# Attention steps written out one after another, with the next group's row maxima spread over twelve batches

### What does this kernel compute?

```
qkv = layernorm(x) @ w_qkv + b_qkv            # q, k, v: (2, 1024, 16, 32)
scores = einsum("bqhd,bkhd->bhqk", q, k) / 32
scores = where(key <= query, scores + slope[head] * (key - query), lowest)
attn = softmax(scores)                        # over the keys
out = einsum("bhqk,bkhd->bqhd", attn, v) @ w_proj + b_proj
x = x + layernorm(out)                        # then 8 experts, two for each token
```

### What was edited?

- The loop over steps is gone on every engine; all eight steps are written out, with constant thresholds.
- The maxima of a group take twelve batches: batches 9 to 11 of one step (1, 2 and 3 units) and batches 0 to 8 of the next (3 in each, 2 in the last). For group 1 five are made ahead of all scores and the other 27 in batches 0 to 8 of step 1.
- The units of a head come in another order: blocks 7, 3, 6, 2, 5, 1, 4, 0 instead of 7, 0, 6, 1, 5, 2, 4, 3.
- The transposed shifts go to the last 128 columns of bank 2, behind the second score pair of batch 9 (before: bank 0, ahead of that pair). The second unit of the next group waits for them to be read.
- Queries and keys are loaded once the exponentials of the pair that they replace are done; only the values wait for its value products. The sums have a semaphore for each pair, and reciprocals one of their own. Sums are inverted one batch later.
- The slopes of all groups come in one transfer at the start.

```
-MAX_UNITS = [(h, i) for h in range(4) for k in range(QT // 2) for i in (QT - 1 - k, k)]
+MAX_UNITS = [(h, i) for h in range(4) for k in range(QT // 2) for i in (QT - 1 - k, QT // 2 - 1 - k)]
-MAX_PER_BATCH = [3, 4, 3, 4, 4, 4, 3, 4, 3, 0, 0, 0]
-SHIFT_AT = MAX_BY + 1
+EARLY = 5
+SHIFT_AHEAD = 3
+MAX_PER_BATCH = [1, 2, 3, 3, 3, 3, 3, 3, 3, 3, 3, 2]
+def spread_maxima():
+    at = [[] for _ in range(STEPS * BATCHES)]
+    for it in range(1, STEPS):
+        end = it * BATCHES - SHIFT_AHEAD
+        first, u, counts = end - BATCHES, 0, MAX_PER_BATCH
+        if it == 1:
+            n, u = end, EARLY
+            first, counts = 0, [(NM - u + n - 1 - k) // n for k in range(n)]
+        for g, count in zip(range(first, end), counts):
+            at[g] += [(it, k) for k in range(u, u + count)]
+            u += count
+    return at
-INVERT_AT = 4
+INVERT_AT = 5
+SHIFT_BANK, SHIFT_COLS = 2, slice(3 * P, 4 * P)
+SHIFT_CLEAR = 1
+MAX_AT = spread_maxima()
+SHIFT_AT = {it * BATCHES - SHIFT_AHEAD: it for it in range(1, STEPS)}
...
+            sp.dma_start(slp[:, :, :], slp_in.rearrange("g p h -> p g h")).then_inc(b_tab, 16)
...
-                    sp.wait_ge(b_pv, (it - 2) * NS + (pair + 1) * NS // 2)
-                if pair == 0 and not (isinstance(it, int) and it < 2):
-                    load_slopes(it, par)
+                if it >= 2:
+                    sp.wait_ge(b_exp, 2 * ((it - 2) * NS + (pair + 1) * NS // 2))
...
+                if it >= 2:
+                    sp.wait_ge(b_pv, (it - 2) * NS + (pair + 1) * NS // 2)
+                if it:
+                    load_values(it, pair)
...
+            load_pair(2, 0)
+            store_pair(0, 0)
+            store_rows(1)
+            for it in range(1, STEPS - 2):
+                load_pair(it + 1, 1)
+                store_pair(it - 1, 1)
+                store_recips(it - 1)
+                load_pair(it + 2, 0)
+                store_pair(it, 0)
+                store_rows(it + 1)
...
                     act.wait_ge(att_stored[g // 2], 16 * it)
-                    if g == 0:
-                        act.wait_ge(sums_moved, 16 * (5 * it - 1))
+                    act.wait_ge(sums_in[g // 2], 32 * it)
...
+                if u == SHIFT_CLEAR and it:
                     pe.wait_ge(b_shlo, it)
...
+            def pe_batch(g):
+                it, b = divmod(g, BATCHES)
+                units = MAX_AT[g]
+                if it == STEPS - 1 and b in PROJ_AT:
+                    project_first(PROJ_AT.index(b))
+                for at in units[0:1]:
+                    max_scores(*at)
+                if b == 0:
+                    pe.wait_ge(b_rows, 32 * (it + 1))
+                    pe.wait_ge(b_rows_init, min(it + 1, 2))
+                scores_of(it, 2 * b)
+                for at in units[1:2]:
+                    max_scores(*at)
+                scores_of(it, 2 * b + 1)
+                if g in SHIFT_AT:
+                    transpose_shifts(SHIFT_AT[g])
+                for at in units[2:]:
+                    max_scores(*at)
+                if b == 1:
+                    pe.wait_ge(b_vin[it % 2], 32 * (it // 2 + 1))
+                    pe.wait_ge(b_init, 1)
+                if g:
+                    of, last = divmod(g - 1, BATCHES)
+                    for v in (2 * last, 2 * last + 1):
+                        values_of(of, v)
             transpose_shifts(0)
+            for u in range(EARLY):
+                max_scores(1, u)
+            for g in range(STEPS * BATCHES):
+                pe_batch(g)
```

More of the change, by code:

```diff
@@ L256, in build @@
         pos_b = place(ctx, "pos_b", [P, 16], F32)
-        slp = [place(ctx, f"slp{n}", [P, 4], F32) for n in range(2)]
+        slp = place(ctx, "slp", [P, GROUPS, 4], F32)
         key_bias = [place(ctx, f"key_bias{n}", [P, 4, 8], F32) for n in range(2)]
@@ L449, in build @@
         b_raw = sem("b_raw")
-        sums_moved = sem("sums_moved")
+        sums_in = [sem(f"sums_in{pair}") for pair in range(2)]
+        recs_out = sem("recs_out")
         b_rec = sem("b_rec")
@@ L585, in store_pair @@
                 sp.wait_ge(b_raw, 4 * it + 2 * pair + 2)
-                if pair == 0 and not (isinstance(it, int) and it == 0):
+                if pair == 0 and it:
                     sp.wait_ge(b_rec, it)
@@ L845, in _ @@
             pool.wait_ge(b_rows_init, 2)
-            with pool.Fori(1, STEPS // 2) as n:
-                tables(2 * n, 0, n)
-                tables(2 * n + 1, 1, n)
+            for it in range(2, STEPS):
+                tables(it)
             def normalise_heads(c):
@@ L967, in shift_rows @@
                 act.wait_ge(b_shT, it + 1)
-                if not (isinstance(it, int) and it == 0):
+                if it:
                     act.wait_ge(b_rows, 32 * it)
-                act.copy(shift_hi[:, :], ps[0:4 * QT, 0, 0:P]).then_inc(b_shhi, 1)
+                act.copy(shift_hi[:, :], ps[0:4 * QT, SHIFT_BANK, SHIFT_COLS]).then_inc(b_shhi, 1)
             def root(n):
@@ L1001, in _ @@
                 act.wait_ge(v_stored[s], 16 * CHUNKS)
-            act_step(1, 1)
-            with act.Fori(1, STEPS // 2) as n:
-                act_step(2 * n, 0)
-                act_step(2 * n + 1, 1)
-            act_step(STEPS, 0, maxima=False)
+            for it in range(STEPS):
+                act_step(it)
             copy_out(STEPS - 1, 3)
@@ L1158, in row_max @@
                     dve.wait_ge(b_alibi, it * 4 + h + 1)
-                if u == 0 and not (isinstance(it, int) and it == 0):
+                if u == 0 and it:
                     dve.wait_ge(b_shift, it)
@@ L1166, in row_max, with shifts @@
                     rowmax[:, h, i:i + 1]).then_inc(b_max, 1)
-            def shifts(it, par):
+            def shifts(it):
                 dve.wait_ge(b_max, it * NM + NM)
-                if not (isinstance(it, int) and it == 0):
+                if it:
                     dve.wait_ge(b_shT, it)
@@ L1642, in values_of @@
                 width = CH * (qc + 1) - q0
-                if j == 0 and not (g == 0 and isinstance(it, int) and it == 0):
-                    pe.wait_ge(b_raw, it * 4 + g)
+                if j == 0 and 4 * it + g:
+                    pe.wait_ge(b_raw, 4 * it + g)
                 for e in range(2):
```

243 lines of the change are left out of this document (92 added, 151 removed).

### Where does the old version spend its time?

One profiled execution on the slowest core, in us unless ns is written; L12 is line 12 of the kernel. 1 busy time (PEld: TensorE's weight loads), 2 busy tenths in 40 slices (PEclk: granted clock), 3 DMA queues, 4 the chain that ended last, 5 costly groups with the idle time before them and its releaser, 6 DMA issues. The chain is left out here.

```text
span 919.2 us, 15464 instructions
## 1 busy us (share of the span) xinstructions
PE 781.4 (85%) x4660; PEld 493.0 (54%) x4674; DVE 474.5 (52%) x1161; ACT 382.2 (42%) x714; POOL 239.1 (26%) x202
## 2 busy tenths in 40 slices
PE   4999999579888898898889978796978687999975
PEld 3877876344444444454444433263645465777753
DVE  5544437547464646464646313455656442754266
ACT  4222221044556465556464635352535632444211
POOL 4700022414222312222223020314242440000372
PEclk9999999859999999999999989798989797999988
DMA  9999966452524241434348042333541315995265
GB/s 287 257 282 277 352 169 215 125 126 55 120 66 108 63 114 42 113 68 109 78 94 206 15 156 74 109 102 137 169 182 56 124 49 115 259 290 136 87 201 216
DMA packets 108877, 133.34 MB, mean 145 GB/s; under 512 B 51920, under 2 KB 70992, under 8 KB 107792
## 3 DMA queue, kind: packets, MB, share of 16 engines
q1 hardware_dynamic: 86832, 106.84, 41.7%
q0 software_dynamic: 15728, 19.73, 9.7%
q10 hardware_dynamic: 6256, 6.03, 2.2%
HBM read 84.54 MB, written 50.59 MB: 147 GB/s over the span
## 5 line engine op out<-in xcount | busy, mean ns | idle before, releaser
L1163 DVE CUSTOM_DVE_ANT_0 ps<-ps,alibi 128x1024 f32<-128x1024 f32 (+7 forms) x256 | 191.5, 777 | 154.5 <-PE ps L1563 150.1
L962 ACT ACTIVATE probs<-ps,key_bias 128x512 f32<-128x512 f32 (+3 forms) x384 | 193.9, 583 | 158.2 <-PE ps L1635 96.2
L816 POOL TENSOR_SCALAR alibi<-rel_b,slp 128x1024 f32<-128x1024 f32 x32 | 91.1, 2849 | 305.2 <-DVE rowmax L1163 162.6
L1563 PE MATMUL ps<-k_st,q_st 96*128 96x512 f32 (+3 forms) x384 | 127.7, 394 | 37.9 <-DVE rowmax L1163 22.9
L1651 PE MATMUL ps<-probs,v_st 128*32 128x512 f32 (+3 forms) x768 | 149.0, 506 | 5.6 <-ACT raw L983 4.9
L1651 PE MATMUL ps<-probs,ones 128*32 128x512 f32 (+3 forms) x768 | 149.0, 506 | 0.0
L1563 PEld LDWEIGHTS ps<-k_st,q_st 96*128 96x128 f32 x384 | 65.3, 193 | 95.2 <-DVE rowmax L1163 62.9
L1629 PE MATMUL ps<-q_st,k_st 98*128 98x512 f32 (+3 forms) x384 | 110.8, 374 | 3.2 <-ACT probs L962 2.7
L1629 PEld LDWEIGHTS ps<-q_st,k_st 98*128 98x128 f32 x384 | 65.3, 195 | 30.3 <-ACT probs L962 20.1
L1651 PEld LDWEIGHTS ps<-probs,v_st 128*32 128x32 f32 x768 | 40.7, 110 | 72.5 <-issue 49.9
L1785 PE MATMUL ps<-xsT,w13r 128*128 128x256 bf16 (+1 forms) x552 | 68.3, 281 | 9.7 <-DMA xsT<-rows_by_expert 9.6
(11 more groups left out here) (181 smaller groups left out, 1184.6 us busy)
## 6 DMA issues: line engine op xcount, KB each, us to landing
qk_split<-qk_out SPq DMA_DIRECT2D x32, 512.0 KB, 8.3
q_st<-qk_split SPq DMA_DIRECT2D x48, 256.0 KB, 4.6
k_st<-qk_split SPq DMA_DIRECT2D x48, 256.0 KB, 6.5
results_by_tile<-ro ACTq DMA_DIRECT2D x23, 256.0 KB, 4.4
w13r<-in_w POOLq DMA_DIRECT2D x16, 352.0 KB, 33.2
x_a<-in_x SPq DMA_DIRECT2D x4, 1024.0 KB, 8.4
v_rows<-v_out SPq DMA_DIRECT2D x16, 256.0 KB, 3.8
v_st<-v_rows SPq DMA_DIRECT2D x16, 256.0 KB, 7.3
```

What stands on the lines that cost most here:

```text
L816: pool.tensor_scalar(alibi[h % 2][:, :], rel_b[:, :], slp[par][:, h:h + 1], None, ALU.mult).then_inc(b_alibi, 1)
L962: act.activation(probs[:, v % 4, e, 0:width], ps[:, score_bank(v, e), 0:width], ACT.Exp, bias=key_bias[par][:, 2 * pair + e, j - 4 * qc + ...
L1163: dve.tensor_tensor_reduce(scores, scores, alibi[h % 2][:, S - width:S], 1.0, -3e38, ALU.add, ALU.max, rowmax[:, h, i:i + 1]).then_inc(b_m ...
L1563: last = pe.matmul(ps[:, max_bank(u) + c // 512, 0:w], q_st[par][0:96, h, i * P:(i + 1) * P], k_st[par][0:96, h, c:c + w], start=True, sto ...
```

### What were the times without the change?

| | |
|---|---|
| median of 3 runs | 917.83 us (912.9 to 920.66) |
| the profiled execution | 920.99 us, its span 919.2 us |
| TensorE busy, matmuls | 781.4 us, 85% of the span |
| VectorE busy | 474.5 us, 52% |
| ScalarE busy | 382.2 us, 42% |
| GpSimd busy | 239.1 us, 26% |
| mean granted TensorE clock | 0.945 of full |

### What was expected?

The prediction took TensorE as the bound, with its waits in attention all that reordering could recover. 16.3 + 6.6 + 4.9 + 1.5 - 3.5 - 2.4 - 1.0 = 22.4 us, giving a median of 895 us, range 884 to 910.

### Faster or slower?

New time over old: 0.954, so faster.

The changed kernel takes 875.9 us (median of 4 runs, 870.5 to 880.4) against 918.8 for the kernel before: a ratio of 0.954, 95% interval 0.947 to 0.961. The profiled execution took 875.7 us, 45.3 less than the one before.

A forecast was written before the change was run, and what follows sets the result against it.

The forecast's parts named there:

- the three owners of idle time: TensorE's recurring waits in attention: row maxima 21.9 us, shifts 6.6, copy of the attended values 4.9; together 33.4.
- its three losses: Charges in attention: early maxima of step 1 3.5 us, six maxima in batches 9 to 11 2.4, late keys 1.0.
- idle that the records hide: Rival, 12% together with unrolling paying: gaps after matmuls exceed the records by 0.1 us at 54 waits, 5 us; together 885.
- Maxima: Attention, seven steps: at most three maxima a batch cut TensorE's 21.9 us of row-maximum waits; gain 16.3 (0 to 21.9).
- Transpose: Batch 9: with the transpose behind both score pairs, TensorE no longer waits for the shifts; gain 6.6 us.
- Copy: ScalarE's copy of the first group waits only for its own pair's sums, so TensorE's waits for it go; gain 4.9 us.
- Clock: Near 350 us: three microseconds of TensorE work at clock 0.50 return to full rate as waits ahead go; gain 1.5 us.
- Maxima in batches 9 to 11: Second score pair of batch 9 finds its bank taken, about 0.4 us a step; loss 2.4 in six steps (0 to 5).
- Keys: Keys needed by batch 9, three batches earlier, land on the edge of being late; loss 1 us (0 to 16).
- Early maxima: Step 1: five maxima ahead of everything run without score pairs between them, clock low longer; loss 3.5 us (1 to 7).
- Unrolling: Attention loops written out on every engine: no gain, 0 us, 2 at most.
- The slower rival: Rival, 6%: keys land too late, TensorE stands 4 us at batch 9 of six steps, clock 1.5 more each; 928 us.

The follow-up runs named there:

- unrolled (1): The kernel before with its five attention loops written out and nothing else changed: 916.7 us, ratio 0.995 to the kernel before.
- early release (10): The kernel before with queries and keys loaded once the exponentials of the replaced pair are done, values still after its value products: 915.9 us, ratio 0.997.
- old spread (2): The changed kernel with the maxima of a step back in batches 0 to 8, three or four in most: 901.3 us, ratio 0.979.
- old order (11): The changed kernel with the old order of a head's units (blocks 7 0 6 1 5 2 4 3): 883.2 us, ratio 0.961.
- run 3: The changed kernel with the transpose of the shifts back between the score pairs of batch 9: 876.2 us, ratio 0.953.
- run 5: The changed kernel with ScalarE's copy waiting again for the second pair's sums of the group before: 878.7 us, ratio 0.954.
- run 7: The changed kernel with a pair's queries and keys loaded only after the value products of the pair they replace: 943.6 us, ratio 1.028.
- run 6: The changed kernel with no early maxima, all 32 of group 1 in batches 0 to 8 of step 1: 877.9 us, ratio 0.954.
- run 4: The changed kernel without early maxima, step 1's maxima in batches 2 to 8, first values loaded ahead of the second key pair: 881.7 us, ratio 0.954.
- run 9: The changed kernel with an early copy of group 1's first queries and keys, loaded behind the fourth of the last chunk's stores: 870.0 us, ratio 0.949.
- runs 8: The changed kernel with an early copy of group 1's first queries and keys, loaded ahead of the last chunk's stores: 877.5 us, ratio 0.955.

### Why was the prediction wrong?

*The direction was right, and so was the mechanism in the main*: the three owners of idle time went, nothing took their place, and steps shrank. The size was wrong by half, and the failing step was the **sum**: it priced each wait at its recorded idle time, which left out 7.8 us. The sum's second error are its three losses: 6.9 us charged, 1.0 found (below). The prediction had the right thing as a rival ("idle that the records hide", 12%), priced at 0.1 us a wait, and turned it down with the earlier trace rows, which speak about loops alone.

What a wait costs can be read directly. Before, ahead of the maxima unit that begins at 263.41 with 0.56 of idle time:

```profile
262.56 0.29 PE L1635 MATMUL ps<-future,identb 128*128 128x128 bf16 x2
```

After, two masks again and then a maxima unit, without a wait:

```profile
272.47 0.29 PE L1637 MATMUL ps<-future,identb 128*128 128x128 bf16 x2
272.56 0.48 PE L1568 MATMUL ps<-k_st,q_st 96*128 96x512 f32 x1
```

Start to start it is 0.09 us without a wait and 0.85 with it. The wait cost 0.76, of which 0.56 is shown as idle and 0.20 as busy time of the masks: the pair of masks takes 0.29 to its modelled end, but what follows may start 0.09 after its beginning. This pair is no exception: in the six steps of the changed kernel, what follows a unit of scores or of maxima without a wait begins 0.16 us ahead of that unit's modelled end, and what follows a mask 0.19 (medians). The six steps say much the same in sum (waits and low clock counted in them; busy less half the low clock in the last column):

| kernel | length | busy | waits | us at 0.50 | busy, corrected |
|---|---|---|---|---|---|
| before | 284.9 | 254.4 | 48 | 3.4 | 252.8 |
| unrolled (1) | 286.4 | 255.2 | 48 | 6.8 | 251.7 |
| early release (10) | 282.3 | 256.7 | 42 | 10.2 | 251.6 |
| old spread (2) | 271.9 | 253.5 | 35 | 3.4 | 251.8 |
| old order (11) | 249.1 | 245.3 | 12 | 0 | 245.3 |
| changed | 247.9 | 245.0 | 11 | 0 | 245.0 |

From before to after 7.8 us of corrected busy time went with 37 waits, 0.21 each; against the runs 1, 2 and 10 it is 0.18 to 0.28. The number of waits is not all of it: run 2 has 13 fewer than the kernel before, and only 1.0 us less. By the 0.16 to 0.19 of single records the 37 waits hide 6 to 7 of the 7.8 us; the rest stays open. The Trainium skill, "Perfetto Trace Analysis", Identifying the Most-Contended Engine, says that matmul busy time is no good measure of the distance to the roofline, because pipelined matmuls look smaller in the trace. The trace agrees that this time misleads, though it shows another side of it: 7.8 us of it vanished, beside the clock's share, with no matmul.

Point by point:

- *Maxima*: forecast 16.3 from 21.9; recorded 16.6. That it fits so well is partly luck: the six steps gave 17.5 (19.6 to 2.1, where I had left 0.8 in each), and step 1 lost 0.9 (2.3 to 3.2). The order of the units, from which the 0.8 was worked out, is worth 0.2 a step (run 11). With the hidden part the spread is worth 24.0 in the six steps (run 2).
- *Transpose*: 6.6 forecast and all of it gone, but not for its new place (run 3): the new spread, with its emptier batch 8, brings it (run 2).
- *Copy*: 4.9 forecast and gone, for another reason than I gave (runs 5 and 10).
- *Clock*: 1.5 forecast; 3.4 us at 0.50 went, 1.7 at most.
- *Maxima in batches 9 to 11*: 2.4 charged; TensorE has no wait for exponentials there. *Keys*: 1.0 charged; in step 2 the load was released at 257.7, its last key issue began at 260.0 and landed 6.5 later, and batch 9's maxima began at 268.10 without a wait. The margin is under 2 us, and run 7 shows what lies beyond. *Early maxima*: 3.5 charged, some 1.0 found (run 6); and the clock, which was to stay low longer, was back at about 201.7 us, 1 us earlier than before.
- *Unrolling*: 0 forecast, and 0 found in the steps. By the rule that the prediction cites from the Trainium skill, "Runtime: NRT & Kernel Launch", Instruction fetch mechanics, three returns on each engine could have shown there. Run 1 doesn't bear it out: 286.4 us without them, 284.9 with.
- *Slopes*: 0; the first bias is used at 20.75 us, where it was 21.14.
- *The slower rival*: its mechanism is real, and was underpriced. I reckoned 1.5 us of clock for each late key; run 7 shows 4.9 a step, and two late pairs.

In the seven steps of the profiled pair 38.3 us went: 22.4 as forecast, 7.8 of busy time that went with the waits, 5.9 from three charges that came to 1.0 instead of 6.9, 1.2 from a shorter first wait (12.0 instead of 13.2), and 1.0 that I don't account for. The other 7.4 lie before the first transpose (1.4) and after the last (6.0), where no work of TensorE was moved. Whether that last stretch is shorter on average with the change stays open: in the profiles of the three kernels built on the one before it took 402 to 405 us, in the ten built on the changed one 393 to 404. It goes along with the granted clock early in it, from 60 to 80 us behind the last transpose. Before:

```profile
575.82:595.82 20.00, 14.82 (x80) 5.65 (x73) 8.05 (x17) 6.92 (x12) 8.06 (x4) 0.77 0.32 102
```

After:

```profile
536.13:556.13 20.00, 14.81 (x84) 6.03 (x77) 8.50 (x17) 7.00 (x13) 7.92 (x4) 0.83 0.36 113
```

Runs 2 and 3 (394.1 and 394.9) had 0.91 there, run 4 (402.6) 0.78. What sets it was not tried.

### What carries over to other kernels?

Price a wait of TensorE by the starts on its two sides, not by the idle time between the records: compare with the same pair of instructions where nothing waits, and add the difference for every wait (about 0.2 us here, a quarter of the wait shown above). Compare a stretch's busy time between kernels that do the same work; if it differs, waits or the clock are in it. And when work is moved ahead, move the release of its inputs first: here one gate decided between 43 us faster and 24 slower.

### What did the runs show of the hardware?

- The granted clock makes repeated waits of some 2.7 us twice as dear: in run 7's six steps eleven of them, 29.6 us, brought 62 us at 0.50, which cost 29 more. In the kernels with waits of 0.1 to 1.6 us (before, runs 1, 2 and 10) 3 to 10 us were at 0.50, mostly at other places in each; where hardly a wait was left (the changed kernel, runs 3 to 6 and 11) none were.
- After the idle stretch at the head of step 1 TensorE ran at 0.50 for a while: until about 202 us in the changed kernel, where it began at 186, 205 in run 5 (begun at 188), 197.7 in run 6 (186), and 190.5 in run 9 (173).
- 1.5 MB of loads ahead of stores that an output slot waits for put 9.1 us onto the first stage, 7.1 of them in ScalarE's wait for these slots; the same loads four stores later cost nothing there (runs 8 and 9).
